# Cross attention, self attention and expert layer in one kernel: the order of the engines' work inside an attention slot is rearranged

**Trace summary.** How to read it: one execution, slowest core, us unless ns; L and a number is a source line. 1 busy time by engine, 2 the same in 40 slices (tenths; PEclk the granted TensorE clock), 3 DMA queues, 4 the chain that set the end, 5 groups by cost and what they waited for, 6 DMA issues and landing times. The chain is left out here.

```text
span 184.5 us, 4417 instructions
## 1 busy us (share of the span) xinstructions
PE 158.1 (86%) x1625; PEld 112.8 (61%) x1625; DVE 120.7 (65%) x218; ACT 83.0 (45%) x217; POOL 102.1 (55%) x195
## 2 busy tenths in 40 slices
PE   7687899699786699889957879899979999999980
PEld 2435456366554465555635546589868888888870
DVE  5539775567683346887789758479587338865254
ACT  2221476354564131566536556484143453522360
POOL 6640899827669733586947458235868633200053
PEclk9999999999999558999999999999999999999998
DMA  5845125622035206023050013544900000020001
GB/s 173 276 177 199 62 70 181 229 78 74 20 69 189 60 7 236 18 78 115 10 183 16 2 30 123 182 177 121 369 4 0 0 4 0 0 59 4 0 0 59
DMA packets 13654, 16.85 MB, mean 91 GB/s; under 512 B 1664, under 2 KB 10176, under 8 KB 13376
## 3 DMA queue, kind: packets, MB, share of 16 engines
q1 hardware_dynamic: 11040, 13.61, 21.3%
q10 hardware_dynamic: 2592, 2.95, 5.4%
HBM read 8.53 MB, written 0.56 MB: 49 GB/s over the span
## 5 line engine op out<-in xcount | busy, mean ns | idle before, releaser
L1111 DVE TENSOR_REDUCE negmax<-s_ps 128x8 f32<-128x1024 f32 x30 | 36.5, 1216 | 19.4 <-PE s_ps L878 19.0
L662 ACT ACTIVATE probs<-t_ps 128x1024 f32<-128x1024 f32 x32 | 32.7, 1023 | 32.8 <-PE t_ps L910 32.8
L878 PEld LDWEIGHTS s_ps<-terms 31*128 31x128 f32 x240 | 16.1, 191 | 14.5 <-issue 10.1
L498 POOL TENSOR_TENSOR on<-o_sb,rl 128x256 f32<-128x256 f32 x16 | 11.7, 733 | 20.5 <-DVE rl L1119 20.4
L878 PE MATMUL s_ps<-terms 31*128 31x128 f32 x240 | 20.4, 289 | 1.5 <-DVE negmax L1111 1.5
L910 PE MATMUL t_ps<-terms 32*128 32x128 f32 x256 | 21.6, 287 | 0.0
L927 PE MATMUL o_ps<-probs,v_flat 128*32 128x128 f32 x512 | 21.3, 287 | 0.0
L1119 DVE RECIPROCAL rl<-l_sb 128x128 f32<-128x128 f32 x16 | 15.1, 946 | 9.1 <-DMA l_sb<-o_sb 6.2
L910 PEld LDWEIGHTS t_ps<-terms 32*128 32x128 f32 x256 | 17.1, 189 | 2.2 <-issue 2.2
L484 POOL TENSOR_SCALAR ms<-ss 128x1 f32<-128x1 f32 (+2 forms) x15 | 4.1, 272 | 22.2 <-ACT junk L710 21.8
L868 PE MATMUL s_ps<-causal_bf,ident_bf 128*128 128x512 bf16 x32 | 10.5, 413 | 5.7 <-DVE negmax L1111 4.6
(11 more groups left out here) (193 smaller groups left out, 365.7 us busy)
## 6 DMA issues: line engine op xcount, KB each, us to landing
terms<-parts SPq DMA_DIRECT2D x15, 256.0 KB, 2.7
terms<-parts SPq DMA_DIRECT2D x16, 128.0 KB, 2.5
probs<-gates_dram SPq DMA_DIRECT2D x2, 1024.0 KB, 6.8
gate_rows<-gates_dram SPq DMA_DIRECT2D x2, 768.0 KB, 4.6
l_sb<-o_sb SPq DMA_DIRECT2D x32, 32.0 KB, 1.8
gate_w<-in_gate ACTq DMA_DIRECT2D x6, 128.0 KB, 2.2
up_w<-in_up ACTq DMA_DIRECT2D x6, 128.0 KB, 2.6
down_w<-in_down ACTq DMA_DIRECT2D x3, 256.0 KB, 2.7
```

Of the source, the lines that this page charges most:

```text
L498: pool.tensor_tensor(on[:, i % 2, :].rearrange("p (u q) -> p u q", u=2), o_sb[:, i % 2, :].rearrange("p (u q) -> p u q", u=2), rl[:, i % 2 ...
L662: act.activation(probs[:, i % 2, P * h:P * (h + 8)], t_ps[:, :], ACT.Exp, scale=SCALE)\
L878: mm = pe.matmul(s_out[:, at_c:at_c + P], of[:, 0, c], of[:, 1, c], start=not causal, stop=True, skip_group_check=causal)
L1111: dve.tensor_reduce(negmax[:, i % 2, 8 * half:8 * (half + 1)], max_bank(u)[:, :].rearrange("p (h k) -> p h k", h=8), AX_X, ALU.max, negate ...
```

**Timings so far.**

| | before |
|---|---|
| median of two runs | 188.34 us |
| the profiled execution's own time | 186.28 us |
| its span in the profile | 184.5 us |
| TensorE matmul busy | 158.1 us (86%) |
| VectorE busy | 120.7 us (65%) |
| GpSimd busy | 102.1 us (55%) |
| ScalarE busy | 83.0 us (45%) |
| mean granted clock | 0.968 |

**Computes.**

```python
# x, ctx: (8, 128, 128) f32; D = 128, 16 heads of 8, 8 experts of width 128, dense width 512
x = x + attention(layernorm(x), ctx, ctx)            # 16 heads, softmax, biases on q, k, v, out
n = layernorm(x)
h = n + rmsnorm(causal_attention(n) @ wo)            # 16 heads again
dense = h + rmsnorm((silu(h @ w1) * (h @ w3)) @ w2)
probs = softmax(n @ router)                          # top 2 of 8 experts
moe = rmsnorm(sum_top2(probs * expert(n)))
out = x + dense + moe
```

**Patch.** Each slot gets three places for the rounds of x, kq, v and h where it had two. The first round of the self attention (x and kq of f = 4) moves from slot 7 to the end of slot 6 and the first place of slot 7. The kq of f = 5 to 7 go behind the second scores, and their split (low halves) follows the second maximum in the same slot, not the start of the next. From f = 4 on, q and k are evacuated by one copy and split by one subtraction over 128x512, and the terms go out in three DMAs. The residual, the layer-norm statistics and the attention norm stand between the two maxima; the reciprocal moves behind the second. The routing of the first half is cut into five pieces over slots 11 to 15. Three weight splits go from slot 8 to slots 17 to 19, some loads to later slots, and the mean and epsilon of one root-mean-square go into the square on ScalarE.

```diff
-        X_OF = {(2, 0): 2, (3, 0): 3} | {(2 * p + 7, 0): NP + p for p in range(NP)}
-        KQ_OF = {(2, 1): 2, (3, 1): 3} | {(2 * p + 7, 1): NP + p for p in range(NP)}
+        X_OF = {(2, 0): 2, (3, 0): 3, (6, 2): NP} | {(2 * p + 7, 0): NP + p for p in range(1, NP)}
+        KQ_OF = {(2, 1): 2, (3, 1): 3, (7, 0): NP} | {(2 * p + 7, 1): NP + p for p in range(1, NP)}
...
-        SPLIT_AT = {n + 1: f for (n, _), f in KQ_OF.items()}
+        TERMS_AT = {n + place: f for (n, place), f in KQ_OF.items()}
+        KQ_IN = {n: f for (n, _), f in KQ_OF.items()}
...
-        WEIGHTS = {3: (4,), 4: (5,), 5: (6,), 6: (7,), 7: (8,), 8: (9, 10, 11), 20: (0,), 21: (1,), 22: (2,), 23: (3,)}
+        WEIGHTS = {3: (4,), 4: (5,), 5: (6,), 6: (7,), 7: (8,), 17: (9,), 18: (10,), 19: (11,), 20: (0,), 21: (1,),
+                   22: (2,), 23: (3,)}
-        BEFORE = {2: 4, 3: 2, 4: 2, 5: 2, 6: 4}
+        BEFORE = {2: 4, 3: 2, 4: 2, 5: 2, 6: 4, 9: 1}
...
 # GpSimd, in slot n
+                at(normalise, item_at(n - 5))
                 at(mask_probs, self_at(n - 3) if n - 3 - GAP < PE_MASKED else None, 1)
-                at(rstd_a, self_at(n - 6))
-                for j in WEIGHTS.get(n, ()):
-                    split_weights(j)
                 at(mask_probs, self_at(n - 2) if n - 2 - GAP < PE_MASKED else None, 0)
-                at(normalise, item_at(n - 4))
-                at(split_x, X_OF.get((n, 0)) if n > 4 else None)
...
 # ScalarE, a kq round from f = 4 on
-                    act.copy(parts[:, f % 2, part, :], src).then_inc(done, 1)
+                    act.copy(parts[:, f % 2, 0:4:3, :], qk_bank).then_inc(q_hi, 1)
 # ScalarE, in slot n
                 at(exps, item_at(n - 2), 1)
+                evac_round(n, 1)
                 at(evac_o, item_at(n - 3))
                 at(attn_square, self_at(n - 5))
...
 # TensorE, in slot n
                 at(scores_for_max, item_at(n), 1)
                 at(scores_for_exp, item_at(n - 2), 1)
+                front_round(n, 1)
                 at(probs_v, item_at(n - 3), 1)
                 at(gates_transpose, GATE_T.get(n))
                 for J in EARLY.get(n, ()):
                     ff_block(J)
-                front_round(n, 1)
+                front_round(n, 2)
...
 # VectorE, the low halves from f = 4 on
+                    dve.tensor_tensor(parts[:, f % 2, 1:3, :], qk_bank, parts[:, f % 2, 0:4:3, :].bitcast(F32),
+                                      ALU.subtract).then_inc(q_lo, 1)
 # VectorE, in slot n
-                at(split_k, SPLIT_AT.get(n))
-                at(split_q, SPLIT_AT.get(n))
                 at(maxima, item_at(n), 0)
-                at(reciprocal, item_at(n - 4))
+                at(residual, cross_at(n - 5))
+                at(ln2_stats_of, cross_at(n - 5))
+                at(attn_scale, self_at(n - 6))
+                at(attn_norm, self_at(n - 7))
+                at(route_shift, {NI + GAP - 6: 0}.get(n))
+                at(route_probs, {NI + GAP - 5: 0}.get(n))
+                at(route_above, {NI + GAP - 4: 0}.get(n))
+                at(route_equal, {NI + GAP - 4: 0}.get(n))
+                at(route_before, {NI + GAP - 3: 0}.get(n))
+                at(route_gates, {NI + GAP - 2: 0}.get(n))
...
                 at(maxima, item_at(n), 1)
-                at(residual, cross_at(n - 5))
-                at(ln2_stats_of, cross_at(n - 5))
-                at(attn_scale, self_at(n - 6))
-                at(attn_norm, self_at(n - 7))
+                at(split_qk, KQ_IN.get(n))
+                at(reciprocal, item_at(n - 4))
...
-                at(route_shift, {NI + GAP - 5: 0, NI + GAP - 2: 1}.get(n))
-                at(route_above, {NI + GAP - 4: 0, NI + GAP: 1}.get(n))
-                at(route_gates, {NI + GAP - 3: 0, NI + GAP + 1: 1}.get(n))
+                at(route_shift, {NI + GAP - 1: 1}.get(n))
+                at(route_probs, {NI + GAP: 1}.get(n))
+                at(route_above, {NI + GAP: 1}.get(n))
+                at(route_equal, {NI + GAP: 1}.get(n))
+                at(route_before, {NI + GAP + 1: 1}.get(n))
+                at(route_gates, {NI + GAP + 1: 1}.get(n))
```

More of the change, by code:

```diff
@@ L1 @@
+import math
 from contextlib import ExitStack
@@ L85, in build @@
         on = sb("on", [P, 2, 2 * P])
-        aw = sb("aw", [P, 2, D])
+        aw = sb("aw", [P, 2, D + 1])
         awn = sb("awn", [P, 2, D])
-        junk = sb("junk", [P, D])
+        junk = sb("junk", [P, D + 1])
         stats = sb("stats", [P, 2, B, 6])
@@ L267, in at @@
                 stage(which, *args)
-        X_OF = {(2, 0): 2, (3, 0): 3} | {(2 * p + 7, 0): NP + p for p in range(NP)}
-        KQ_OF = {(2, 1): 2, (3, 1): 3} | {(2 * p + 7, 1): NP + p for p in range(NP)}
-        V_OF = {(1, 0): 0, (1, 1): 1, (4, 1): 2, (5, 1): 3} | {(2 * p + 8, 1): NP + p for p in range(NP)}
-        H_OF = {(NI + GAP + 3, 0): 0, (NI + GAP + 3, 1): 1, (NI + GAP + 5, 0): 2, (NI + GAP + 7, 0): 3}
-        SPLIT_AT = {n + 1: f for (n, _), f in KQ_OF.items()}
+        PLACES = range(3)
+        X_OF = {(2, 0): 2, (3, 0): 3, (6, 2): NP} | {(2 * p + 7, 0): NP + p for p in range(1, NP)}
+        KQ_OF = {(2, 1): 2, (3, 1): 3, (7, 0): NP} | {(2 * p + 7, 1): NP + p for p in range(1, NP)}
+        V_OF = {(1, 0): 0, (1, 2): 1, (4, 2): 2, (5, 2): 3} | {(2 * p + 8, 2): NP + p for p in range(NP)}
+        H_OF = {(NI + GAP + 3, 0): 0, (NI + GAP + 3, 2): 1, (NI + GAP + 5, 0): 2, (NI + GAP + 7, 0): 3}
+        TERMS_AT = {n + place: f for (n, place), f in KQ_OF.items()}
+        KQ_IN = {n: f for (n, _), f in KQ_OF.items()}
         GATE_T = {NI + GAP - 2: 0, NI + GAP + 2: 1}
@@ L280, in build @@
         for n in range(SLOTS):
-            for place in range(2):
+            for place in PLACES:
                 for kind, table in (("x", X_OF), ("kq", KQ_OF), ("v", V_OF)):
@@ L284, in build @@
                         ROUNDS.append((kind, table[n, place]))
+        X_SPLIT = {n + (place > 0): f for (n, place), f in X_OF.items() if f >= NP}
         rank = {which: n for n, which in enumerate(ROUNDS)}
@@ L290, in k_bank @@
         def k_bank(f):
-            return (o_ps, m_ps)[f][:, 0:2 * P] if f < 2 else f_ps[:, 0:2 * P]
+            return (o_ps, m_ps)[f][:, 0:2 * P] if f < 2 else f_ps[:, 2 * P:4 * P]
         def q_bank(f):
-            return (t_ps[:, 0:2 * P], o_ps[:, 2 * P:4 * P])[f] if f < 2 else f_ps[:, 2 * P:4 * P]
+            return (t_ps[:, 0:2 * P], o_ps[:, 2 * P:4 * P])[f] if f < 2 else f_ps[:, 0:2 * P]
+        qk_bank = f_ps[:, :].rearrange("p (w n) -> p w n", w=2)
         def max_bank(u):
@@ L316, in build @@
         N_EARLY = sum(len(v) for v in EARLY.values())
-        WEIGHTS = {3: (4,), 4: (5,), 5: (6,), 6: (7,), 7: (8,), 8: (9, 10, 11), 20: (0,), 21: (1,), 22: (2,), 23: (3,)}
-        LOADS = {1: (4, 6), 2: (6, 8), 3: (8, 10), 4: (10, 12), 5: (0, 2), 6: (2, 4)}
+        WEIGHTS = {3: (4,), 4: (5,), 5: (6,), 6: (7,), 7: (8,), 17: (9,), 18: (10,), 19: (11,), 20: (0,), 21: (1,),
+                   22: (2,), 23: (3,)}
+        LOADS = {1: (4, 6), 2: (6, 8), 5: (8, 10), 6: (10, 12), 7: (0, 2), 9: (2, 4)}
+        LOADS_DOWN = {11: (0, 4), 13: (4, 8), 15: (8, 12)}
         PE_MASKED = NI - 2
@@ L327, in terms_full @@
         def terms_full(f):
-            return terms_in[f % 2], 64 * (f // 2 + 1)
-        BEFORE = {2: 4, 3: 2, 4: 2, 5: 2, 6: 4}
+            return terms_in[f % 2], 48 * (f // 2 + 1) + (0 if f % 2 else 16)
+        BEFORE = {2: 4, 3: 2, 4: 2, 5: 2, 6: 4, 9: 1}
         BETWEEN = {2: 4, 3: 1, 4: 3, 5: 1, 6: 2, 8: 1}
@@ L351, in _, with take_terms, take_high, first_terms @@
             sp.dma_start(pc_sb[:, :], proj_c).then_inc(ld_pc, 16)
[L353 to L360, removed]
+            def take_terms(f, t, of):
+                sp.dma_start(terms[t:t + 125:4, f % NT].bitcast(F32), parts[:, f % 2, of, :].bitcast(F32))\
+                    .then_inc(terms_in[f % 2], 16)
+            def take_high(n, part):
+                sp.dma_start(terms[0:125:4, 0, :, n, :].bitcast(F32), parts[:, 0, part, :].bitcast(F32))\
+                    .then_inc(terms_in[0], 16)
+            def first_terms():
+                sp.wait_ge(terms_set, 2)
+                sp.wait_ge(k_hi, 1)
+                take_high(1, 3)
+                sp.wait_ge(q_hi, 1)
+                take_high(0, 0)
+                sp.wait_ge(q_lo, 1)
+                take_terms(0, 1, slice(1, 4, 2))
+            def send_terms(f):
                 if f < NT:
@@ L365, in terms_high @@
                     sp.wait_ge(sk_ready, 4 * (f - NT + 1))
-                sp.wait_ge(k_hi, f + 1)
-                take_terms(f, 0, (1,), 1, 2)
                 sp.wait_ge(q_hi, f + 1)
[L369 to L374, removed]
+                take_terms(f, 0, slice(0, 4, 3))
+                sp.wait_ge(*((k_lo, f + 1) if f < NP else (q_lo, f + 1)))
+                take_terms(f, 2, slice(0, 3, 2))
                 sp.wait_ge(q_lo, f + 1)
-                take_terms(f, 1, (0, 1), 0, 2)
+                take_terms(f, 1, slice(1, 4, 2))
```

(107 more changed lines are left out.)

**Effect.** Change in run time: +3.0%.

The kernel after takes 196.19 us (median of 11 runs, 192.23 to 202.1), the kernel before beside it 192.26 us (10 runs, 186.89 to 196.67). The ratio is 1.0295, 95% interval 1.0149 to 1.0441: slower, by 1.5 to 4.4%; whether by more than 2% this interval leaves open. Measured a second time, beside other runs of the kernel before, it was 1.0594 (1.0477 to 1.0711). Part of that scatter is the granted clock: over twelve runs of the kernel after it went from 0.952 (192.35 us) down to 0.897 (202.1 us).

The account below looks back on a forecast made before the run. The prediction took a loop between TensorE and VectorE, scores waiting on the maxima before them, to bound the attention slots. Its terms, 6 + 1 - 0.7, about 6.3 us saved, led to 182 us, range 177 to 188.5.

Parts of the forecast that it names:

- The turn from cross to self attention costs 10.7 us beyond its steps, and about 6 us of it come back: 52.29 to 70.98 us: empty slot costs 10.7 us; starting first self q and k half a slot earlier returns about 6.
- If the clock holds: Condition on the 6 us at the turn, where the clock's fall to 0.76 and 0.73 lost TensorE about 5 us.
- Each step behind a kq round takes 4.45 us, and routing between the maxima gives back 1 us there: Self-attention steps behind kq rounds: 1.8 us over the usual step; routing between the maxima returns perhaps 1 us.
- The later reciprocal costs 0.5 to 1 us: Slots with a kq round: split waits for ScalarE's copy, reciprocal behind it, delaying normalising and output projection; 0.5 to 1 us charged.
- What lies behind slot 16 only shifts: After the attention slots: what lies behind slot 16 is TensorE's own work and only shifts in time.
- The way to the other side: Projection waits 0.5 us in each of 16 slots, clock falls elsewhere for 5 us: 13 us lost, about 195; slower 0.10.

**Why the prediction was wrong.**

The forecast was 182 us with a range of 177 to 188.5; measured were 196.19 us beside 192.26 us for the kernel before, a ratio of 1.0295 (1.0149 to 1.0441). The direction failed. (The forecast started from 188.34 us for the kernel before, 3.9 us under what it took beside the kernel after; the change is a loss against either.)

**Main cause.** The first self-attention round of q and k (f = 4), moved half a slot ahead, costs time, and does not bring the 6 us that it was given. On one chip, the kernel after with its reciprocal, normalising and row sums back in their old places took 199.15 us with the early round and 186.98 us without it; before took 189.36 us there. So what is left of the change without these moves costs nothing that can be seen. Most of the 12 us is the order of one DMA queue: with the maxima of item 6 sent ahead of the terms of f = 4, and reciprocal and sums back, the kernel took 188.95 us against 189.37 us for before on its chip, 10 us better by these differences, though across two chips. In the trace of the kernel after, the maxima are ready at 53.3 us, are sent at 59.0 us, and TensorE stands 4.8 us. The 2 us that remain are inside the scatter. One wait that can belong to them is that of the transpose for f = 4, 3.0 us for a layer norm that isn't done when the reciprocal is early.

**Second cause, hidden behind the first.** The late reciprocal. With the early round, its queue mended and the row sums on time, the kernel is 6.9 us over before with the reciprocal late and 0.4 us under it with the reciprocal early: 7.3 us, across two chips, and 7.0 us by the fastest runs. With the round of f = 4 back in its place it is 3.3 us over with reciprocal and sums late and 2.4 us under with both as they were, 5.7 us, but only 0.8 us by the fastest runs. With the early round present and the queue as it is, it shows nothing (199.15 us without it, 198.76 us with it, same chip). The other way round the early round's cost shows less while the reciprocal is late: with the round alone put back the kernel was 3.3 us over before, the kernel after 3.9 and 9.4 us over before in two comparisons. So the two costs do not add up, and only the kernels with both taken out were level with before.

Point by point:

- *The turn from cross to self attention costs 10.7 us beyond its steps, and about 6 us of it come back.* This step failed. The turn took 18.1 us where it took 18.7, so 0.6 us came back. The prediction priced the earlier start of the terms, and did not ask what else is in the list of the queue that carries them: in slot 7 they stand ahead of the maxima on which TensorE's next scores wait. It also put at nothing that the change sends the row sums a slot later at each kq round. The reciprocal of item 0 waits 1.7 us for them, the clock falls right behind, and the kernel comes to the turn 3.6 us late; with the sums alone put back it came there at 51.78 us in place of 55.86, but took longer over the turn and won nothing (197.06 us, 7.7 us over before).
- *If the clock holds.* It did not. Span times (1 - clock) rose from 5.9 to 11.0 us in the profiled executions; on one chip its mean over the runs was 16.3 us for the kernel after, 10.6 us for before and 8.6 us with round, reciprocal and sums all put back. The dips at 40 and 58 us each follow a stretch in which TensorE had stood, 0.47 and 0.42 of 2 us busy, and the third, from 75 us, follows a wait of 1.15 us in the projection. So the clock is taken here as what the waits bring with them; no run held the clock fixed to show it.
- *Each step behind a kq round takes 4.45 us, and routing between the maxima gives back 1 us there.* The reading was too wide: before, the step behind the round of f = 6 took 2.73 us (78.76 to 81.49), and outside the turn only the one behind f = 7, where the routing of the first half stood as well, took 4.45 us. That step was mis-sized on the small side: it is 2.64 us now (97.61 to 100.25), 1.8 us less. Timeline of VectorE in the kernel after:

```profile
97.61 1.23 DVE L1152 TENSOR_REDUCE negmax<-s_ps 128x8 f32<-128x1024 f32 x1
98.78 0.69 DVE L1134 TENSOR_TENSOR parts<-f_ps,parts 128x512 fp32r<-128x512 f32 x1
99.39 0.94 DVE L1160 RECIPROCAL rl<-l_sb 128x128 f32<-128x128 f32 x1
100.25 1.18 DVE L1152 TENSOR_REDUCE negmax<-s_ps 128x8 f32<-128x1024 f32 x1
```

  Split (L1134) and reciprocal alone stand between those two maxima. But the stretch from the first maximum of item 9 to the last of item 15 went from 38.6 us (70.98 to 109.57) to 42.0 us (73.99 to 116.00), so the gain was given back in the other slots.
- *The later reciprocal costs 0.5 to 1 us.* Mis-sized: 7.3 us where it shows most clearly. The charge was put only on the slots with a kq round, but the chain reciprocal (0.94 us), normalising (0.73 us), projection stands in every slot, ahead of TensorE's second scores. TensorE waited 7.7 us there in eight waits, before 2.0 us in one.
- *What lies behind slot 16 only shifts.* It held nearly: from the first gated product to the end it is 62.5 us (130.53 to 193.0) against 62.1 us (122.40 to 184.5).
- *The way to the other side: the projection waits in each slot, and the clock falls in another place for 5 us, 195 us.* This rival came close in its time and in both its mechanisms: 7.7 us of waits for 8 (though in eight places and not 16, and 2.0 us of them were there before), and 5.1 us more of lost clock. Slower had only one chance in ten. That 195 us came out is in part luck, as the main cause was not in it: with the reciprocal put back together with its sums, nothing was won (199.15 us).

What stays open: why the kernel after lost 2.95% in one comparison and 5.9% in the other, and how much of each dip of the clock belongs to which wait. No kernel that only fills the waits of TensorE was tried.

**What to carry to other kernels.**

Moving a round earlier moves its DMA too: write down the in-order list of the queue that carries it, and ask for each entry behind it whether its data could be ready first and who waits for it. Two orders that were tuned together (here the place of the reciprocal and the moment its sums are sent) have to be undone together: with the reciprocal and normalising alone put back it waited 15.5 us for its late sums, and the kernel took 206.86 us, 17.5 us over before. And where two costs hide each other, only the four combinations tell them apart. Where the clock can fall behind a wait, as TensorE's did here, price a new wait with a half-speed stretch behind it as well.

**What the runs showed of the hardware.**

A single core's kernel with many waits of TensorE scatters together with its clock: six runs of one kernel on one chip had mean clocks from 0.878 to 0.936 and took 204.2 to 195.6 us, the run with the lowest clock the longest.

A short stand can be followed by a dip: the one from 40 us on in the kernel after followed a wait of 1.9 us in the projection, at the end of a stretch in which TensorE was busy 1.63 and then 0.47 of 2 us. But the length of the wait alone does not tell. In the kernel before TensorE waited 2.01 us until 34.05 us, and the clock stayed at 1.00 (stretch and length; busy time of PE, PEld, DVE, ACT, POOL; clock; DMA share; GB/s):

```profile
32.00:34.00 2.00, 0.04 (x4) 0.00 (x0) 1.83 (x2) 0.57 (x2) 1.33 (x5) 1.00 0.66 197
34.00:36.00 2.00, 1.95 (x36) 1.14 (x36) 0.49 (x1) 0.40 (x1) 1.92 (x5) 1.00 0.69 231
```

In the same way a wait of 1.15 us in the projection at the end of the turn was followed by 0.50 in the kernel after, and by 1.00 in the kernel with the maxima of item 6 sent first.
